# Four megakernel layers: written-out layer norms and a reordered norm-expert loop

## The chip, the cores and the metric

One core of one Trainium2 chip. The metric is the device time of one execution in microseconds; of several runs the median counts.

## The reference

Four layers work on a stream of 4 × 1024 tokens of 128 features (gated delta rule and strain attention among them, each with a mixture of experts behind it). What matters here are two pieces. Layer norms, eight of them:

```python
def _layernorm(x, axis=-1, eps=1e-05):
    m = jnp.mean(x, axis=axis, keepdims=True)
    v = jnp.var(x, axis=axis, keepdims=True)
    return (x - m) / jnp.sqrt(v + eps)      # some with gain and shift behind it
```

And the third layer's experts ("norm experts"): every token goes to its two best of 8 experts. An expert multiplies by a 128 × 256 matrix, adds a bias, norms the 256 values, applies gain, shift and gelu, multiplies back by a 256 × 128 matrix, and the result is weighted and added.

## The kernel before

The stream lies in SBUF with the features on the 128 partitions and the 4096 tokens along the free dimension, in 8 blocks of 512. Every engine's program is written by hand, stage by stage; engines meet through semaphores alone, and a stage ends in a barrier. A float32 product shows as two passes of PE.

**layer_norm** (L126) is called eight times: norm0 to norm3 ahead of layers (L218 writes `normed`), pre1 and pre2 in the transformer block (ACT applies gain and shift at L188), out2 and out3 behind the expert stages (VectorE applies them at L224 and adds to the stream at L227). It runs three loops over the 8 blocks. First PE forms the mean by a product with a matrix of 1/128 (L153), VectorE subtracts it (L199), ACT squares (L179). Then PE sums the squares: the tile of squares is the weight, the moving operand one column (L160), so that the variances of 4096 tokens stand as 128 × 32; ACT takes the root (L182) and five small VectorE operations give 1/std (L118 to L123). Last, VectorE builds a diagonal matrix of 1/std for each block (L206), PE spreads it over the partitions by a product with ones (L169), and VectorE multiplies (L218 or L221). In the mean loop PE runs at most two blocks ahead, as its two banks come free.

**top2_norm_experts** (L795) sorts the tokens into 39 slots of 256 rows, one expert each, by indirect DMAs, and then runs 39 steps, with 8 more for the lag, in a fixed order on each engine, all written out:
- SP loads slot b (12 buffers) when slot b-12 has gone back (L847).
- PE: product of slot b with the first matrix (L872, p_h), transposition of slot b+1 (L862, p_t), turn of the scaled rows of slot b-6 (L884, p_z), product of slot b-7 with the second matrix (L893, p_y).
- VectorE: copy of the transposed slot b+1 (L940), fetch of the expert number and bias add of slot b (L952, "held"), scaling of slot b-6 by 1/std (L964), weighting of the result of slot b-7 (L973, "back"). On every fourth step a reciprocal for four slots (L959).
- ACT: squares of slot b with their sum (L916), on every fourth step the root (L922), gelu of slot b-6 (L930).
- POOL: two indirect DMAs send the result of a slot home (L988).

All PSUM tiles have two buffers; held has nine. Behind the loop the results are loaded in order and added (L901, L904, L978).

Of the kernel before, what the change touches and what calls it, by code (L numbers as in the profile page):

```python
# [14 lines left out]
ACT = mybir.ActivationFunctionType  # L15
ALU = mybir.AluOpType
AX_X = mybir.AxisListType.X

P = 128
# [106 lines left out]
def layer_norm(core, name, source, write, eps, gain=None, shift=None, add=False, group=None):  # L126

    nc, st = core.nc, Stage(core, name)
    with st.ctx:
        centred, squares = st.sb("centred", [P, NBLK, BLK]), st.sb("squares", [P, 2, BLK])  # L130
        flat = centred[:, :, :].rearrange("p n t -> p (n t)")
        std, rstd, eps_col = st.sb("std", [P, TILES]), st.sb("rstd", [P, TILES]), st.sb("eps", [P, 1])
        diag, scaled = st.sb("diag", [P, 2, 4, P]), st.sb("scaled", [P, 2, BLK])
        p_mean, p_var, p_rstd = st.ps("p_mean", [P, 2, BLK]), st.ps("p_var", [P, BLK]), st.ps("p_rstd", [P, 2, BLK])
        (mean_s, centred_s, square_s, var_s, std_s, rstd_s, diag_s, spread_s, scaled_s, out_s, chain_s, eps_s) = (
            st.sem(n) for n in ("mean", "centred", "square", "var", "std", "rstd", "diag", "spread", "scaled",
                                "out", "chain", "eps"))
        block = st.block()

        @block.gpsimd  # L140
        def _(pool):
            nc.gpsimd.memset(eps_col[:, :], eps).then_inc(eps_s, 1)

        @block.tensor
        def _(pe):
            if group is not None:
                for s in group:
                    pe.wait_ge(s, 16)

# [6 lines left out]
            with pe.Fori(0, NB) as b:  # L156
                for u in range(2):
                    pe.wait_ge(square_s, b * 2 + (AHEAD + u + 1))
                    for s in range(4):
                        last = nc.tensor.matmul(p_var[:, bass.ds(b * 8 + (u * 4 + s), 1)],  # L160
                                                squares[:, u, s * P:(s + 1) * P], core.w("mean128")[:, 0:1],
                                                start=True, stop=True)
                    last.then_inc(var_s, 1)

            with pe.Fori(0, NB) as b:
                for u in range(2):
                    pe.wait_ge(diag_s, b * 2 + (AHEAD + u + 1))
                    pe.wait_ge(scaled_s, b * 2 + (AHEAD + u - 1))
                    nc.tensor.matmul(p_rstd[:, u, :], core.w("ones"), diag[:, u, :, :], start=True,  # L169
                                     stop=True).then_inc(spread_s, 1)  # L170

        @block.scalar
        def _(act):
            with act.Fori(0, NB) as b:
                for u in range(2):
                    act.wait_ge(var_s, b * 2 + (AHEAD + u - 1))
                    act.wait_ge(centred_s, b * 2 + (AHEAD + u + 1))
                    act.wait_ge(eps_s, AHEAD + 1)
                    nc.scalar.activation(squares[:, u, :], flat[:, bass.ds(b * T + u * BLK, BLK)],  # L179
                                         ACT.Square).then_inc(square_s, 1)  # L180
            act.wait_ge(var_s, AHEAD + NBLK)
            nc.scalar.activation(std[:, :], p_var[:, 0:TILES], ACT.Sqrt, bias=eps_col[:, :]).then_inc(std_s, 1)  # L182
            if gain is not None and not add:
                with act.Fori(0, NB) as b:
                    for u in range(2):
                        act.wait_ge(scaled_s, b * 2 + (AHEAD + u + 1))
                        act.wait_ge(std_s, AHEAD + 1)
                        nc.scalar.activation(write(b, u), scaled[:, u, :], ACT.Identity, scale=gain,  # L188
                                             bias=shift).then_inc(out_s, 1)

        @block.vector
        def _(dve):
            if group is not None:
                for s in group:
                    dve.wait_ge(s, 16)
            with dve.Fori(0, NB) as b:
                for u in range(2):
                    dve.wait_ge(mean_s, b * 2 + (AHEAD + u + 1))
                    nc.vector.tensor_tensor(flat[:, bass.ds(b * T + u * BLK, BLK)], source(b, u), p_mean[:, u, :],  # L199
                                            ALU.subtract).then_inc(centred_s, 1)  # L200
            dve.wait_ge(std_s, AHEAD + 1)
            newton_rsqrt(Chain(dve, rstd_s), nc, rstd[:, :], std[:, :], p_var[:, 0:TILES], eps)

            def diagonal(b, u):
                dve.wait_ge(spread_s, b * 2 + (AHEAD + u - 1))
                nc.vector.tensor_tensor(  # L206
                    diag[:, u, :, :], core.w("ident").rearrange("p (o t) -> p o t", o=1).to_broadcast([P, 4, P]),
                    rstd[:, bass.ds(b * 8 + u * 4, 4)].rearrange("p (s o) -> p s o", o=1).to_broadcast([P, 4, P]),
                    ALU.mult).then_inc(diag_s, 1)

            with dve.Fori(0, NB) as b:  # L211
                for u in range(2):
                    diagonal(b, u)
                for u in range(2):
                    dve.wait_ge(spread_s, b * 2 + (AHEAD + u + 1))
                    xc = flat[:, bass.ds(b * T + u * BLK, BLK)]
                    if gain is None:
                        nc.vector.tensor_tensor(write(b, u), xc, p_rstd[:, u, :], ALU.mult).then_inc(scaled_s, 1)  # L218
                        continue
                    dve.wait_ge(out_s, b * 2 + (AHEAD + u - 1))  # L220
                    nc.vector.tensor_tensor(scaled[:, u, :], xc, p_rstd[:, u, :], ALU.mult).then_inc(scaled_s, 1)  # L221
                    if add:
                        dve.wait_ge(scaled_s, b * 2 + (AHEAD + u + 1))
                        nc.vector.tensor_scalar(scaled[:, u, :], scaled[:, u, :], gain, shift, ALU.mult,  # L224
                                                ALU.add).then_inc(chain_s, 1)
                        dve.wait_ge(chain_s, b * 2 + (AHEAD + u + 1))
                        nc.vector.tensor_tensor(write(b, u), write(b, u), scaled[:, u, :], ALU.add).then_inc(out_s, 1)  # L227
# [567 lines left out]
def top2_norm_experts(core):  # L795
# [3 lines left out]
    with keep:  # L799
# [22 lines left out]
        with st.ctx:  # L822
# [86 lines left out]
            def _(act):  # L909
                act.wait_ge(eps_s, AHEAD + 1)  # L910
                for b in steps:
                    if b < SLOTS1:
# [11 lines left out]
                    a = b - lag  # L924
                    if 0 <= a < SLOTS1:
                        e = act.value_load(table[0:1, a:a + 1], min_val=0, max_val=experts - 1)
                        act.wait_ge(y_s, AHEAD + a - 1)
                        act.wait_ge(z_s, AHEAD + a + 1)
                        for f in range(2):
                            last = nc.scalar.activation(hidden[:, a % 2, f, :], p_z[:, a % 2, f, :], ACT.Gelu,  # L930
                                                        scale=core.w("L2_g1")[:, bass.ds(e * 2 + f, 1)],
                                                        bias=core.w("L2_s1")[:, bass.ds(e * 2 + f, 1)])
                        last.then_inc(gelu_s, 1)

            @block.vector
            def _(dve):
# [6 lines left out]
                for b in steps:  # L943
                    if b + 1 < SLOTS1:
                        copy_in(b + 1)
# [8 lines left out]
                    a = b - lag  # L954
# [1969 lines left out]
def packing():  # L2924

    return {
        "const": [("ident", P, P), ("ones", P, P), ("mean128", P, P), ("pick8", 8, 8 * P), ("priority", P, 9), ("mean256", P, 15), ("prior", P, P), ("counts", P, 40)],
# [22 lines left out]
def packed(x):  # L2950
# [57 lines left out]
    for l in range(LEVELS - 1):  # L3008
# [29 lines left out]
        "mean128": np.full((P, P), 1.0 / P, np.float32), "pick8": pick8.reshape(8, -1),  # L3038
        "mean256": rep(np.where(np.arange(15) == 7, np.float32(1.0 / 256), np.float32(0.0))), "priority": rep(np.arange(9, 0, -1, dtype=np.float32)), "L1_WA": pad(x["L1_attn_WA"], P).T, "L1_WB": pad(x["L1_attn_WB"], P).T, "L1_WC": x["L1_attn_WC"].T,
# [156 lines left out]
```

## Time and profile before

| | us |
|---|---|
| median of 3 runs (lowest, highest) | 5964.23 (5948.98, 5965.6) |
| the profiled execution | 5963.85 |
| its span | 5962.1 |
| PE, VectorE, ACT, POOL busy | 4335.7, 3243.6, 2705.7, 1971.1 |
| granted TensorE clock, mean | 0.81 |

The stages run one after another, so the page's shares are averages over stages with different limits; the rows below are of the stages that the change touches. Times count from the start of the span. A number behind an operation such as x4 counts instructions that the answer merges into one row; the clock is a share of 2.4 GHz, so 0.50 is the lower of its two levels.

### The profile page before, as it was taken

The page shows a single profiled execution, that of the slowest core. Times are in us where ns is not written, and L with a number is a line of the kernel's source. Part 1 is how long each engine was busy: PE and PEld are TensorE (multiplying, and loading weights), DVE is VectorE, ACT ScalarE, POOL GpSimd, SP SyncE. Part 2 cuts the span into 40 slices and gives each one's busy share as a digit, 9 for nine tenths or more (in the row PEclk, how much of TensorE's full clock was granted, in tenths as well). Part 3 has the DMA queues.
Part 4 walks back from the last instruction along what each step waited for, and adds up shares of the span by engine and source line. Part 5 has one row for each costly group of instructions (what it writes and reads, how often), then busy time and mean ns, then how long its engine had stood idle before and what let it go on. Part 6 is the DMA issues. An engine that isn't in the chain of part 4 may idle for free. (4 is left out here: it accounts for less than half of the span.)

```text
span 5962.1 us, 99092 instructions
## 1 busy us (share of the span) xinstructions
PE 4335.7 (73%) x38809; PEld 2772.5 (47%) x38809; DVE 3243.6 (54%) x4895; ACT 2705.7 (45%) x4141; POOL 1971.1 (33%) x1513
## 2 busy tenths in 40 slices
PE   6897798798799488884867766767666653566668
PEld 2785696587388233333636512223222223453443
DVE  6446545644744377762331377777778762233443
ACT  4323323422522155662335398887889760330111
POOL 3332332432432322102235265655556543230000
PEclk8888888887888689996868888888888775677778
DMA  3000000000000222210202211221212120111000
GB/s 121 2 2 1 1 2 1 1 2 2 1 2 2 79 62 73 75 46 26 73 18 61 97 22 23 42 43 22 43 22 43 30 56 24 41 40 33 0 0 14
DMA packets 154482, 186.44 MB, mean 31 GB/s; under 512 B 79904, under 2 KB 120488, under 8 KB 150600
## 3 DMA queue, kind: packets, MB, share of 16 engines
q1 hardware_dynamic: 142440, 158.10, 10.2%
q0 software_dynamic: 11616, 22.39, 1.1%
q8 instruction: 300, 4.92, 0.3%
q14 instruction: 126, 1.03, 0.1%
HBM read 99.22 MB, written 83.04 MB: 31 GB/s over the span
## 5 line engine op out<-in xcount | busy, mean ns | idle before, releaser
L2187 ACT ACTIVATE strain_soft<-strain_soft,strain_pos 128x1024 f32<-128x1024 f32 x1024 | 1089.2, 1139 | 142.9 <-DVE strain_soft L2005 142.7
L2005 POOL TENSOR_TENSOR strain_soft<-strain_feats 128x1024 f32<-128x1024 f32 x384 | 827.6, 2164 | 642.1 <-PE strain_p_l L2125 628.9
L2125 PE MATMUL strain_p_l<-strain_soft,par_L 128*32 128x512 f32 x4096 | 637.5, 714 | 474.8 <-DVE strain_raw L2218 249.3
L2005 DVE TENSOR_TENSOR strain_soft<-strain_feats,strain_p_f 128x1024 f32<-128x1024 f32 x640 | 752.8, 1213 | 199.0 <-PE strain_p_l L2125 196.0
L1448 ACT ACTIVATE heads_probs<-heads_p 128x512 f32<-128x512 f32 (+3 forms) x768 | 335.5, 489 | 302.2 <-PE heads_p L1346 255.2
L2742 ACT ACTIVATE delta_ysb<-delta_ps 128x256 f32<-128x256 f32 (+1 forms) x384 | 146.9, 383 | 708.3 <-PE delta_ps L2529 617.1
L2125 PEld LDWEIGHTS strain_p_l<-strain_soft,par_L 128*32 128x32 f32 x4096 | 96.0, 118 | 790.7 <-ACT strain_soft L2187 399.7
L2464 POOL TENSOR_TENSOR delta_vT<-delta_vT,par_L0a 128x256 f32<-128x256 f32 x384 | 279.4, 742 | 486.5 <-DVE delta_tt L2823 226.0
L1487 DVE TENSOR_REDUCE heads_tops<-heads_p 128x2 f32<-128x1024 f32 (+3 forms) x384 | 351.2, 953 | 116.1 <-PE heads_p L1369 80.9
L2847 DVE SCALAR_TENSOR_TENSOR delta_acc<-delta_raw,par_L0a,delta_acc 128x1024 f32<-128x1024 f32 x216 | 366.9, 1722 | 25.9 <-ACT delta_acc L2690 20.8
L2440 POOL TENSOR_TENSOR delta_square<-delta_qkT 128x512 f32<-128x512 f32 x128 | 194.9, 1544 | 307.6 <-ACT delta_qkT L2678 307.6
L2831 DVE TENSOR_TENSOR delta_tm<-delta_tm,delta_ps 128x256 f32<-128x256 f32 (+1 forms) x320 | 134.4, 420 | 241.7 <-PE delta_ps L2540 235.4
L2540 PE MATMUL delta_ps<-delta_ysb,delta_tt 64*64 64x64 f32 x4608 | 227.1, 233 | 10.4 <-ACT delta_ysb L2742 1.1
L2529 PE MATMUL delta_ps<-delta_tm,delta_vT 64*64 64x64 f32 x5120 | 212.9, 238 | 16.0 <-DVE delta_tm L2825 14.1
L2550 PE MATMUL delta_ps<-delta_tt,delta_ysb 64*64 64x64 f32 x5120 | 220.3, 225 | 0.0
L2579 PE MATMUL delta_ps<-delta_square,par_L0a 128*128 128x512 f32 x256 | 146.4, 659 | 89.8 <-POOL delta_square L2440 89.8
L1411 PE MATMUL heads_p_o<-heads_probs,heads_value 128*32 128x384 f32 (+3 forms) x1920 | 201.9, 457 | 13.1 <-ACT heads_probs L1448 12.6
L2540 PEld LDWEIGHTS delta_ps<-delta_ysb,delta_tt 64*64 64x64 f32 x4608 | 193.4, 147 | 28.0 <-ACT delta_ysb L2742 28.0
L2529 PEld LDWEIGHTS delta_ps<-delta_tm,delta_vT 64*64 64x64 f32 x5120 | 192.5, 152 | 26.1 <-issue 26.1
L2454 POOL TENSOR_TENSOR delta_dec<-delta_dec,par_L0a 128x512 f32<-128x512 f32 x64 | 80.1, 1271 | 346.8 <-ACT delta_dec L2725 346.8
L2550 PEld LDWEIGHTS delta_ps<-delta_tt,delta_ysb 64*64 64x64 f32 x5120 | 191.3, 142 | 0.0
L1369 PE MATMUL heads_p<-heads_ring 64*128 64x512 bf16 (+3 forms) x768 | 135.5, 350 | 37.0 <-DVE heads_tops L1487 17.9
(537 smaller groups left out, 8993.6 us busy)
## 6 DMA issues: line engine op xcount, KB each, us to landing
strain_band<-bands SPq DMA_DIRECT2D x16, 2048.0 KB, 7.8
heads_ring<-image SPq DMA_DIRECT2D x64, 256.0 KB, 4.0
bands<-strain_weight SPq DMA_DIRECT2D x32, 512.0 KB, 10.2
exp_got<-sent SPq DMA_DIRECT2D x97, 132.0 KB, 2.2
image<-heads_parts SPq DMA_DIRECT2D x48, 256.0 KB, 2.8
sent<-fill SPq DMA_DIRECT2D x26, 396.0 KB, 5.1
results<-heads_taken SPq DMA_DIRECT2D x32, 256.0 KB, 2.0
exp_home<-back SPq DMA_DIRECT2D x16, 512.0 KB, 3.8
```

The lines of the kernel that those rows point to most:

```text
L1411: last = nc.tensor.matmul(p_o[part, lead // 2 * P:], value[:, b % 2, t, head:head + 32], probs[:, g % 3, r, lead::2, :], start=(t == 0), s ...
L1448: nc.scalar.activation(probs[:, g % 3, r, a // P:z // P, :], p_2[:, (2 * j + r) % 3, 0:z - a].rearrange("p (t q) -> p t q", q=P), ACT.Exp, ...
L1487: nc.vector.tensor_reduce(tops[:, :, t, c:c + 1], room[:, :, 0:wide], AX_X, ALU.max).then_inc(free_s, 1)
L2005: neng.tensor_tensor(soft[:, o % FOLD, :], feats[:, group % 2, order(o) + 1:order(o) + 1 + T], of, ALU.subtract).then_inc(sem, 1)
L2125: last = nc.tensor.matmul(p_l[quarter, m % 2, :], core.w("L2a_out")[:, at:at + 32], soft[:, 2 * pair + par, half * BLK:(half + 1) * BLK], ...
L2187: nc.scalar.activation(soft[:, o % FOLD, :], soft[:, o % FOLD, :], ACT.Gelu, bias=pos[:, order(o):order(o) + 1]).then_inc(gelu_s, 1)
L2440: nc.gpsimd.tensor_tensor(square[:, m % 4, :], part, part, ALU.mult).then_inc(nt_s, 1)
L2464: nc.gpsimd.tensor_tensor(bl[g][:, l % 2, :, :], mp[g], core.w("joins")[:, l * HB:(l + 1) * HB].rearrange("p (o t) -> p o t", o=1).to_broa ...
L2529: last = nc.tensor.matmul(v0[g][rows, h, :], bl[g][rows, l % 2, h, :], core.w("ident_half")[rows, :] if l == 0 else tm[g][rows, h, :], sta ...
L2540: last = nc.tensor.matmul(v1[g][rows, h, :], tt[g][rows, h, :], ysb[g][rows, h, :], start=True, stop=True, tile_position=(i * HB, i * HB))
L2550: last = nc.tensor.matmul(v2[g][rows, h, :], ysb[g][rows, h, :], tt[g][rows, h, :], start=True, stop=True, tile_position=(i * HB, i * HB))
L2847: nc.vector.scalar_tensor_tensor(out=acc[:, i % 2, :], in0=raw[:, i % 2, j:j + T], scalar=taps[:, i, j:j + 1], in1=acc[:, i % 2, :], op0=A ...
```

## The change

It has two parts.

The expert loop: at step b VectorE adds the bias of slot b first, then copies in slot b+1, then scales slot b-5 (it was b-6), then weights the result of slot b-7. ACT does the gelu of slot b-6 ahead of the squares of slot b. PE, SP and POOL keep their order.

The layer norm: PE multiplies each block by a matrix "centre" (identity minus 1/128), so that the product is already centred. ACT copies it to SBUF and squares it from PSUM into a second tile. The squares are the moving operand of products with 32 columns cut from "unit" (zero but for one column of 1/128), which add up in one tile of 32 × 128, one row for each tile of 128 tokens. Root and 1/std work on that tile. Spreading is a product of one repeated column of the identity, 32 × 128, with the tile of 1/std, four for each block. VectorE multiplies; where the norm is added to the stream, ACT applies gain and shift (into the tile of centred values, which is then free) and VectorE adds one block later. Rings of products are three deep. All loops are written out. The constants "mean128" and "mean256" (15 columns) give way to "centre" and "unit" (63 columns).

```diff
@@ layer_norm, PE @@
-            with pe.Fori(0, NB) as b:
-                for u in range(2):
-                    pe.wait_ge(centred_s, b * 2 + (AHEAD + u - 1))
-                    nc.tensor.matmul(p_mean[:, u, :], core.w("mean128"), source(b, u), start=True,
-                                     stop=True).then_inc(mean_s, 1)
...
+            for n in range(NBLK + 2):
+                if n < NBLK:
+                    pe.wait_ge(square_s, AHEAD + n - 2)
+                    nc.tensor.matmul(p_c[:, n % ring, :], core.w("centre"), source(n // 2, n % 2), start=True,
+                                     stop=True).then_inc(centre_s, 1)
+                if n >= 2:
+                    m = n - 2
+                    pe.wait_ge(square_s, AHEAD + m + 1)
                     for s in range(4):
...
+                        at = TILES - 1 - (m * 4 + s)
+                        last = nc.tensor.matmul(var, core.w("unit")[:, at:at + TILES], squares[:, m % 2, s * P:(s + 1) * P],
+                                                start=(m == 0 and s == 0), stop=(m == NBLK - 1 and s == 3))
                     last.then_inc(var_s, 1)
...
+            pe.wait_ge(rstd_s, AHEAD + 5)
+            for n in range(NBLK):
+                pe.wait_ge(scaled_s, AHEAD + n - 2)
+                for s in range(4):
+                    tile = n * 4 + s
+                    row = core.w("ident")[0:TILES, tile:tile + 1].to_broadcast([TILES, P])
+                    last = nc.tensor.matmul(p_r[:, n % ring, s * P:(s + 1) * P], row, rstd[:, :], start=True, stop=True)
+                last.then_inc(spread_s, 1)
@@ layer_norm, ACT @@
+            for n in range(NBLK):
+                act.wait_ge(centre_s, AHEAD + n + 1)
+                nc.scalar.activation(centred[:, n, :], p_c[:, n % ring, :], ACT.Copy).then_inc(copied_s, 1)
+                act.wait_ge(var_s, AHEAD + n - 1)
+                nc.scalar.activation(squares[:, n % 2, :], p_c[:, n % ring, :], ACT.Square).then_inc(square_s, 1)
...
@@ layer_norm, VectorE @@
+            for n in range(NBLK + 1):
+                if n < NBLK:
+                    dve.wait_ge(spread_s, AHEAD + n + 1)
                     if gain is None:
...
+                        nc.vector.tensor_tensor(write(n // 2, n % 2), centred[:, n, :], p_r[:, n % ring, :],
+                                                ALU.mult).then_inc(scaled_s, 1)
                         continue
...
+                    dve.wait_ge(moved_s, AHEAD + n - 1)
+                    nc.vector.tensor_tensor(scaled[:, n % 2, :], centred[:, n, :], p_r[:, n % ring, :],
+                                            ALU.mult).then_inc(scaled_s, 1)
+                if add and n >= 1:
+                    to = write((n - 1) // 2, (n - 1) % 2)
+                    dve.wait_ge(moved_s, AHEAD + n)
+                    nc.vector.tensor_tensor(to, to, centred[:, n - 1, :], ALU.add).then_inc(out_s, 1)
@@ top2_norm_experts, ACT: the block of the gelu (a = b - lag) moves ahead of the squares, unchanged @@
@@ top2_norm_experts, VectorE @@
                 copy_in(0)
                 for b in steps:
-                    if b + 1 < SLOTS1:
-                        copy_in(b + 1)
                     if b < SLOTS1:
                         e = dve.value_load(table[0:1, b:b + 1], min_val=0, max_val=experts - 1)
...
                                                 ALU.add).then_inc(held_s, 1)
-                    a = b - lag
+                    if b + 1 < SLOTS1:
+                        copy_in(b + 1)
+                    a = b - lag + 1
                     if 0 <= a < SLOTS1:
                         if a % group == 0:
```

## Rows read from the trace of the kernel before

**Rows 1.** Stretches of all eight norms; one and the sum; columns: busy us per engine, clock.

```profile
core 0: us, PE busy (x) PEld busy (x) DVE busy (x) ACT busy (x) POOL busy (x), PEclk, DMA share, GB/s
...
2947.66:2986.80 39.14, 30.21 (x96) 17.13 (x96) 17.01 (x29) 6.61 (x10) 0.00 (x0) 0.78 0.27 114
...
sum 343.22, PE 253.56 PEld 140.85 DVE 155.20 ACT 67.98 POOL 0.00; mean PE 31.70 PEld 17.61 DVE 19.40 ACT 8.50 POOL 0.00
```

**Rows 2.** Order of time, PE in norm1; columns: start, duration, instruction, [idle before <- releaser].

```profile
2957.61 11.01 PE L160 MATMUL norm_p_var<-par_const,norm_squares 128*128 128x1 f32 x64
...
2971.38 3.77 PE L169 MATMUL norm_p_rstd<-norm_diag,par_const 128*128 128x512 f32 x4 [2.76 <-DVE norm_diag L206]
...
2983.95 1.98 PE L169 MATMUL norm_p_rstd<-norm_diag,par_const 128*128 128x512 f32 x4 [1.61 <-DVE norm_diag L206]
```

**Rows 3.** Stretches: layer two's expert loop; the norm experts' steady steps; their end.

```profile
3190.00:3310.00 120.00, 120.00 (x836) 111.79 (x835) 33.14 (x97) 83.93 (x194) 62.94 (x64) 1.00 0.24 69
5117.46:5319.24 201.78, 127.69 (x550) 107.66 (x550) 72.53 (x191) 83.76 (x212) 59.00 (x60) 0.73 0.13 37
...
5319.24:5355.77 36.53, 21.95 (x108) 19.02 (x108) 10.34 (x35) 12.31 (x25) 17.71 (x18) 0.65 0.05 14
```

**Rows 4.** Waits in the expert loop (5090 to 5355): total us, times, longest.

```profile
PEld exp_p_z L884 <- DVE exp_scaled L964: 97.7, 39, 3.3
```

**Rows 5.** Order of time, all engines, one step of the expert loop.

```profile
5204.65 0.38 PE L862 MATMUL exp_p_t<-par_const,exp_got 128*128 128x128 f32 x2
...
5205.14 0.42 DVE L940 COPY exp_turned_in<-exp_p_t 128x256 f32<-128x256 f32 x1 [0.96 <-PE exp_p_t L862]
5206.02 0.69 DVE L952 TENSOR_TENSOR exp_held<-exp_p_h,par_L 128x512 f32<-128x512 f32 x1 [0.45 <-issue]
5206.24 0.98 POOL L988 DMA_INDIRECT back<-exp_back,exp_got  x1 [0.30 <-issue]
5206.63 0.71 DVE L964 TENSOR_SCALAR exp_scaled<-exp_held,exp_rstd 128x256 f32<-128x256 f32 x2
...
5207.39 0.90 PE L884 MATMUL exp_p_z<-par_const,exp_scaled 128*128 128x128 f32 x4 [2.36 <-DVE exp_scaled L964]
...
5210.04 0.61 DVE L973 TENSOR_SCALAR exp_back<-exp_p_y,exp_got 128x128 f32<-128x128 f32 x2 [2.70 <-PE exp_p_y L893]
```

**Rows 6.** Stretches of the expert loop: PE's groups back to back, twice; two late stretches.

```profile
5137.50:5140.20 2.70, 2.63 (x18) 2.25 (x18) 0.62 (x3) 1.46 (x5) 0.00 (x0) 1.00 0.26 64
5246.60:5251.60 5.00, 4.95 (x18) 4.09 (x18) 0.61 (x2) 1.17 (x4) 0.73 (x1) 0.50 0.12 29
5330.00:5344.00 14.00, 9.94 (x43) 8.76 (x42) 3.71 (x14) 4.09 (x8) 6.89 (x7) 0.50 0.10 31
5345.00:5351.00 6.00, 3.94 (x31) 3.57 (x32) 1.86 (x7) 2.04 (x4) 4.01 (x5) 1.00 0.03 7
```

**Rows 7.** Order of time, VectorE and ACT, a step with the square root.

```profile
5122.50 0.61 DVE L964 TENSOR_SCALAR exp_scaled<-exp_held,exp_rstd 128x256 f32<-128x256 f32 x2
5122.62 0.42 ACT L916 ACTIVATE exp_squares<-exp_held 128x256 f32<-128x256 f32 x1 [1.44 <-DVE exp_held L952]
...
5123.54 1.28 ACT L922 ACT_TABLE_LOAD   x1
...
5126.45 1.02 ACT L930 ACTIVATE exp_hidden<-exp_p_z,par_L 128x256 f32<-128x256 f32 x2
```

**Rows 8.** Order of time, PE, the gathering behind the expert loop: half, then full clock.

```profile
5362.91 3.78 PE L904 MATMUL exp_p_t<-par_const,exp_home 128*128 128x128 f32 x16
...
5388.18 2.05 PE L904 MATMUL exp_p_t<-par_const,exp_home 128*128 128x128 f32 x16
```

**Rows 9.** Groups by line and shape: ACT, then VectorE; columns: busy us, mean ns | idle.

```profile
L496 ACT ACTIVATE route_proj_sq<-route_p_proj 128x512 f32<-128x512 f32 x8 | 4.7, 591 | 0.0
...
L2871 DVE RECIPROCAL delta_rnorm<-delta_norm 128x128 f32<-128x128 f32 x4 | 3.8, 952 | 0.1
...
L2872 DVE TENSOR_TENSOR delta_rnorm<-delta_rnorm,delta_ps 128x128 f32<-128x128 f32 x4 | 1.2, 288 | 0.1
```

**Rows 10.** DMA issues: KB each, median us from issue to landing.

```profile
par_L<-params SPq DMA_DIRECT2D x1, 4625.5 KB, 13.5
```

More of the change, by code:

```diff
@@ L126, in layer_norm @@
 def layer_norm(core, name, source, write, eps, gain=None, shift=None, add=False, group=None):
-    nc, st = core.nc, Stage(core, name)
+    nc, st, ring = core.nc, Stage(core, name), 3
     with st.ctx:
         centred, squares = st.sb("centred", [P, NBLK, BLK]), st.sb("squares", [P, 2, BLK])
[L131 to L137, printed above, removed]
+        std, rstd, eps_col = st.sb("std", [TILES, P]), st.sb("rstd", [TILES, P]), st.sb("eps", [TILES, 1])
+        scaled = st.sb("scaled", [P, 2, BLK])
+        p_c, p_var, p_r = st.ps("p_c", [P, ring, BLK]), st.ps("p_var", [P, BLK]), st.ps("p_r", [P, ring, BLK])
+        var = p_var[0:TILES, 0:P]
+        centre_s, copied_s, square_s, var_s, std_s, rstd_s, spread_s, scaled_s, moved_s, out_s, eps_s = (
+            st.sem(n) for n in ("centre", "copied", "square", "var", "std", "rstd", "spread", "scaled", "moved", "out", "eps"))
         block = st.block()
@@ L182, in _ @@
[L182 to L189, printed above, removed]
+            act.wait_ge(eps_s, AHEAD + 1)
@@ new lines, in _ @@
+            for n in range(NBLK):
[3 more added lines that the diff above has]
+                nc.scalar.activation(squares[:, n % 2, :], p_c[:, n % ring, :], ACT.Square).then_inc(square_s, 1)
+            act.wait_ge(var_s, AHEAD + NBLK)
+            nc.scalar.activation(std[:, :], var, ACT.Sqrt, bias=eps_col[:, :]).then_inc(std_s, 1)
@@ new lines, in _ @@
+            if gain is not None:
+                for n in range(NBLK):
+                    act.wait_ge(scaled_s, AHEAD + n + 1)
+                    if add:
+                        act.wait_ge(copied_s, AHEAD + NBLK)
+                        nc.scalar.activation(centred[:, n, :], scaled[:, n % 2, :], ACT.Identity, scale=gain,
+                                             bias=shift).then_inc(moved_s, 1)
+                    else:
+                        nc.scalar.activation(write(n // 2, n % 2), scaled[:, n % 2, :], ACT.Identity, scale=gain,
+                                             bias=shift).then_inc(moved_s, 1)
@@ L202, in _ @@
[L202 to L216, printed above, removed]
+            dve.wait_ge(std_s, AHEAD + 1)
+            newton_rsqrt(Chain(dve, rstd_s), nc, rstd[:, :], std[:, :], var, eps)
+            dve.wait_ge(copied_s, AHEAD + NBLK)
+            for n in range(NBLK + 1):
+                if n < NBLK:
+                    dve.wait_ge(spread_s, AHEAD + n + 1)
@@ L911, in _ @@
                 for b in steps:
+                    a = b - lag
+                    if 0 <= a < SLOTS1:
+                        e = act.value_load(table[0:1, a:a + 1], min_val=0, max_val=experts - 1)
+                        act.wait_ge(y_s, AHEAD + a - 1)
+                        act.wait_ge(z_s, AHEAD + a + 1)
+                        for f in range(2):
+                            last = nc.scalar.activation(hidden[:, a % 2, f, :], p_z[:, a % 2, f, :], ACT.Gelu,
+                                                        scale=core.w("L2_g1")[:, bass.ds(e * 2 + f, 1)],
+                                                        bias=core.w("L2_s1")[:, bass.ds(e * 2 + f, 1)])
+                        last.then_inc(gelu_s, 1)
                     if b < SLOTS1:
@@ L923, in _ @@
                                                  scale=1.0 / 256).then_inc(std_s, 1)
-                    a = b - lag
[L925 to L933, printed above, removed]
             @block.vector
```

43 lines of the change are left out of this document (3 added, 40 removed).

## The prediction, made before the changed kernel was run

> **What bounds the kernel now.** I read the page first: no engine is busy throughout, so each stage has its own limit, and the two stages that the change touches were read one by one. The busy times of stretches give the eight layer norms: together 343.22 us, in which PE is busy 253.56, DVE 155.20 and ACT 67.98 [rows 1]. No engine is full, and the order of time says why: a norm is three passes in a row (mean, variance, spreading of 1/std), each with a handshake per block. In the second norm the variance ends at 2957.61 + 11.01 = 2968.62, the spreading starts at 2971.38, and its first blocks run at half clock (3.77 us for four passes), its last at full (1.98) [rows 2].
>
> The norm experts' loop (39 steps) is read the same way. From the turn of the first step's scaled rows (5117.46) to that of the 33rd (5319.24) it takes 201.78 us, 6.31 a step, with PE busy 63% and a mean granted clock of 0.73 [rows 3]. The waits name one cause on every step: PE's weight load of the turn (L884) waits for VectorE's scaling (L964), 97.7 us in 39 times [rows 4]. One step shows the chain: PE's turn of the next input starts at 5204.65 for 0.38; DVE copies it in (5205.14), fetches the expert number (0.45 idle), adds the bias (5206.02), scales (5206.63 + 0.71), and only then PE goes on, at 5207.39, after 2.36 idle [rows 5]. The bias add's input had been ready all that time; it stands behind the copy on DVE's queue.
>
> **Part 1, the expert loop.** Scaling is issued one step earlier, the bias add goes ahead of the copy, and ACT's gelu ahead of the squares. No instruction is added, and no DMA is moved. What then limits a step?
> - PE: its four groups back to back took 2.63 at clock 1.00, and 4.95 at 0.50 [rows 6].
> - DVE: from the copy at 5205.14 to the end of the scaling at 5207.34 is 2.20, plus 0.61 for the two scalings of the result and 0.1 for a handover: 2.9 [rows 5].
> - ACT: squares 0.92 (5122.62 to 5123.54), gelu 1.02, and on every fourth step 2.91 for the square root between its two table loads (5123.54 to 5126.45) [rows 7]. (4 × 1.94 + 2.91) / 4 = 2.67; with two handovers of 0.25 a step, an estimate, 3.2.
> - POOL: two indirect DMAs of 0.98 with 0.30 before each, 2.57 [rows 5].
>
> The new waits: held(b+1) on DVE now stands behind back(b-7), so the loop y → back → number → held → copy → next product has 0.7 + 0.45 + 0.6 + 0.4 = 2.2 us on DVE and closes over two steps; at 2.63 per step of PE it isn't the limit. The turn of a step was scaled on DVE a whole step before, so PE meets no wait. The copy of a step now waits for the bias add; PE does the turn and both later groups meanwhile. The square root of a group of four is ready two steps ahead of its first use (it was three), and a group's two table loads (2.91) are covered by the step of slack that the double buffers of p_z and hidden give. If that cover were gone, it would cost at most 2.9 on nine groups, 26 us.
>
> The clock: the wait of 2.36 is what alternates with busy stretches at 0.5. The other expert loop, which has no such wait, has PE busy for all of 120 us at clock 1.00 [rows 3], and 5345 to 5351 stays at 1.00 with PE busy 3.94 of 6.00; against it, 5330 to 5344 stays at 0.50 with 9.94 of 14.00 [rows 6]. Steps of PE work without a gap should rise to full, and I take 3.3 a step, just above ACT's 3.2, between 2.9 (DVE alone) and 4.95 (PE at half clock). 32 × (6.31 - 3.3) = 96 us less.
>
> Ends of the loop. The six first steps each pay about 0.2, as the copy waits for the bias add, but the first turn no longer waits for its scaling, as long again as the later ones (2.36): together some 2 less, both estimates. Until the clock rises I charge 2.5. Behind the 33rd turn the last results took 36.53 [rows 3]; POOL's 2.57 a step for eight steps, and 4 until the first of them, give 25: 11.5 less. Sum 96 + 2 - 2.5 + 11.5 = 107; I take **105**, with bounds of 52 (4.95 a step, tail -6) and 118 (2.95 a step).
>
> One rule speaks against such a tight loop. The scaling pair took 0.61 with POOL idle [rows 7] and 0.71 while POOL issued an indirect DMA, which kept its 0.98 [rows 5]. The Trainium skill (SBUF — State Buffer, Who interferes with whom) says that VectorE's fast SBUF-to-SBUF forms hold a port pair shared with GpSimd for the whole instruction, and that GpSimd, writing descriptors, then blocks fully. The row shows 0.1 on DVE's side only; by the row the sum stays, by the rule it is rival B.
>
> **Part 2, the layer norms.** The centring matrix (identity minus 1/128) replaces the mean product and VectorE's subtraction; ACT copies and squares out of PSUM; the variance goes as 32 rows of one accumulating tile; the spreading is 32 products with a picked row in place of VectorE's diagonals. The loops are written out.
> - First phase: a block costs PE two passes of 512 columns (four took 1.98 at full clock, 3.77 at half, so 0.99 and 1.89 [rows 2]) and eight passes of 128 columns (sixteen took 2.05 and 3.78, so 1.03 and 1.89 [rows 8]). Each of these counts one drain; I take 1.9 at full, 3.6 at half. ACT's two moves of 0.59 [rows 9] stay below that, and the order (product n beside variance n-2) leaves them a block of room. The subtraction on DVE is gone from the path. 8 × 1.9 = 15.2, plus 2.5 for a start at half clock: 17.7, where the second norm took 2968.62 - 2947.66 = 20.96 [rows 1, 2].
> - Middle: 1/std on 32 × 128 needs a reciprocal of 0.95 and four operations of 0.29 [rows 9], 2.1, with the root and handovers 2.8. Before, with smaller operations but a diagonal, 2.76 [rows 2]. Nothing gained.
> - Last phase: eight blocks of eight passes, 8 × 1.0 at full; the gap of 2.8 may lower the clock, 1.5 for that; 0.9 for the first hand-over and the last multiplication of 0.69: 10.4. DVE's multiplications (0.69, as the bias add of the same shape [rows 5]) hide under PE. So 30.9 for a plain norm; one ACT move more, 0.9, for the two of the transformer block, 31.8; in the two that add to the stream DVE's 16 operations of 0.69 are the bound, 11.1 + 1.9 = 13.0, and 33.5 in all.
>
> Sum 4 × 30.9 + 2 × 31.8 + 2 × 33.5 = 254, **89 less** than 343.22. What no row shows is a weight operand that repeats one column and 32-row products: bounded by the passes above at either clock. All at full clock gives 227 (116 less); eight us at half in the first phase and all of the last at half, 306 (37 less). I take the middle, since the rows of norms show both clocks.
>
> The constants grow by 48 columns beside 800 KB; the first product would start 0.1 later. The parameter load issued just ahead of a norm takes 13.5 at most [rows 10] and lands inside even a norm of 30.
>
> **Sum.** The profiled execution took 5963.85 (span 5962.1 and 1.75 around it), 0.4 below the median of 5964.23. 5963.85 - 105 - 89 = **5770**.
>
> **Rivals.**
> - A: PE stays at half clock in the loop, 4.95 a step. For it: 5330 to 5344 [rows 6]; against it: there PE still waited. 52 + 89 less: 5823.
> - B: POOL's two issues, the scaling pair (0.71) and the copy (0.42) exclude each other: 2.57 + 1.13 = 3.7, with a handover 3.9 a step. 32 × 0.6 = 19 back: 5789. POOL's unchanged 0.98 speaks against it.
> - C: the change doesn't do what it says: PE's wait goes over from the scaling to the copy, which now stands behind the bias add, and a step stays near 6. Loop 10 less: 5865. Against it: the copy is a full turn and product group ahead.
> - D: the norms run at half clock, 306 in all: 5822.
> - E, slower: written-out code arrives more slowly than PE runs it. A norm has some 320 PE instructions; the norms would eat up the loop's gain when one takes 42.9 + 105 / 8 = 56 us, from 175 ns per instruction on. At 200 it is 64 us, 8 × 21 - 105 = 64 more: 6028. Against it: sixteen passes and sixteen weight loads of written-out code took 2.05 us, 64 ns each [rows 8].
>
> **How the numbers follow.** Forecast 0.58 (its own range 5735 to 5805), A 0.12, B 0.12, C 0.05, D 0.10, E 0.03. The range from 5735 to 5842 takes in A, B and D, and leaves out C, E and the tails. About 0.3% (18 us) is what a measurement can tell from no change: faster 0.95, same 0.02 (both gains lost), slower 0.03.
>
> **What would show it.** Right: the wait of L884 for the scaling gone from the list of waits; a step of 3.0 to 3.6 at a granted clock near 1; norms of 30 to 34 us, PE without gaps in the first phase; the reciprocal at 0.95. Wrong: a step near 5 at clock 0.5 (A); DMA issues of POOL longer than 0.98 (B); PE waiting for the copy (C); the last phase of a norm at 1.9 per block to its end (D); idle time of PE put down to issue in the norms (E).

## The result, and the profile after

| | before | after |
|---|---|---|
| median, us (4 runs each on one chip) | 5961.05 | 5777.2 |
| ratio after / before, 95% interval | | 0.9697 (0.968 to 0.9713) |
| profiled execution; its span | 5963.85; 5962.1 | 5775.72; 5773.9 |
| eight norms together | 343.22 | 279.99 |
| expert loop, first product to last transfer out | 262.36 | 142.76 |
| stretch between fifth norm and expert loop (no edit in it) | 1693.93 | 1703.63 |

The forecast was 5770, 7 us below the median. The span fell by 188.2: 119.6 in the loop and 63.2 in the norms, with -9.7 in the long stretch and 15.1 in others (each worked out from the table). One of the four executions of the kernel with the new loop alone took 12054.32 at a granted clock of 0.352; the ratio given for that kernel leaves it out.

Busy times of the eight norms, one norm and their sum (columns as in [rows 1]):

```profile
core 0: us, PE busy (x) PEld busy (x) DVE busy (x) ACT busy (x) POOL busy (x), PEclk, DMA share, GB/s
...
2920.55:2955.44 34.89, 31.39 (x144) 22.86 (x144) 7.49 (x13) 10.98 (x18) 0.00 (x0) 0.74 0.33 136
...
sum 279.99, PE 247.46 PEld 181.89 DVE 69.74 ACT 111.91 POOL 0.00; mean PE 30.93 PEld 22.74 DVE 8.72 ACT 13.99 POOL 0.00
```

PE is now busy for 88% of the norms (247.46 of 279.99; before 253.56 of 343.22) and VectorE for less than half of what it was: the handshakes are gone, PE's own time has become the length of a norm. Its order of time in norm1 (the prediction's second norm, and the fourth of the eight in order of time), where [rows 2] stood before:

```profile
2920.55 5.02 PE L152 MATMUL norm_p_c<-stream,par_const 128*128 128x512 f32 x6 [6.77 <-SPq L90]
2925.50 1.06 PE L159 MATMUL norm_p_var<-norm_squares,par_const 128*32 128x128 f32 x8
2926.49 1.12 PE L152 MATMUL norm_p_c<-stream,par_const 128*128 128x512 f32 x2
...
2935.73 2.81 PE L159 MATMUL norm_p_var<-norm_squares,par_const 128*32 128x128 f32 x24
2941.32 13.40 PE L169 MATMUL norm_p_r<-norm_rstd,par_const 32*128 32x128 f32 x64 [2.77 <-DVE norm_rstd L123]
```

Centring (L152) and variance (L159) take turns without a gap. The last row holds what I had missed: 64 spreading products in one stretch of 13.40. The clock of that phase, its first part and the rest:

```profile
2941.32:2942.50 1.18, 1.18 (x8) 1.18 (x9) 0.00 (x0) 0.00 (x0) 0.00 (x0) 0.80 0.00 0
2942.50:2954.72 12.22, 12.21 (x58) 11.92 (x56) 4.82 (x7) 0.00 (x0) 0.00 (x0) 0.50 0.00 0
```

PE is busy for 12.21 of 12.22 us and stays at 1.2 GHz. In each of the eight norms the clock is at 0.50 for the last 9.1 us of this phase or more.

The expert loop: 32 steps from the first turn (L869) to the 33rd, then the end (the counterpart of [rows 3]), and PE's waits in those 32 steps (the counterpart of [rows 4]):

```profile
5081.98:5176.74 94.76, 85.24 (x568) 74.90 (x568) 69.96 (x198) 81.09 (x216) 59.48 (x60) 0.98 0.28 79
5176.74:5201.44 24.70, 13.02 (x93) 11.99 (x91) 9.22 (x30) 10.97 (x23) 17.69 (x18) 0.87 0.07 21
```

```profile
PE exp_p_y L878 <- ACT exp_hidden L903: 8.9, 8, 1.2
PE exp_p_t L847 <- DMA exp_got<-sent: 0.3, 1, 0.3
```

A step is 94.76 / 32 = 2.96. The wait for the scaling is gone from PE's list; what is left is eight waits of the second product (L878) for the gelu, one for each square root. A step with a root, in order of time (the counterpart of [rows 5] and [rows 7]):

```profile
5158.83 1.28 ACT L917 ACT_TABLE_LOAD   x1
...
5160.13 0.30 ACT L917 ACTIVATE exp_std<-exp_total,exp_eps 128x8 f32<-128x8 f32 x1
5160.44 1.28 ACT L903 ACT_TABLE_LOAD   x1
...
5161.22 0.60 PE L869 MATMUL exp_p_z<-par_const,exp_scaled 128*128 128x128 f32 x4
...
5161.74 1.02 ACT L903 ACTIVATE exp_hidden<-exp_p_z,par_L 128x256 f32<-128x256 f32 x2
...
5163.01 1.15 PE L878 MATMUL exp_p_y<-par_L,exp_hidden 128*128 x8 [1.19 <-ACT exp_hidden L903]
...
5165.29 0.60 PE L869 MATMUL exp_p_z<-par_const,exp_scaled 128*128 128x128 f32 x4
```

From turn to turn this step takes 5165.29 - 5161.22 = 4.07. The steps without a root take PE's own time:

```profile
5165.29:5167.85 2.56, 2.56 (x20) 2.34 (x19) 2.07 (x6) 1.66 (x6) 1.96 (x2) 1.00 0.30 82
```

### The profile page after: what moved, and what is told of

It reads as the page before. It is cut to its first block and busy times, and to the rows that moved or that the text cites. A ratio compares the mean times of both kernels' runs of the same rounds, so it can differ in the third digit from the quotient of the medians.

```text
span 5773.9 us, 98069 instructions
## 1 busy us (share of the span) xinstructions
PE 4272.9 (74%) x39193; PEld 2769.3 (48%) x39193; DVE 3154.0 (55%) x4751; ACT 2743.9 (48%) x4218; POOL 1970.4 (34%) x1513
## 5 line engine op out<-in xcount | busy, mean ns | idle before, releaser
L2525 PE MATMUL delta_ps<-delta_ysb,delta_tt 64*64 64x64 f32 x4608 | 229.0, 235 | 10.6 <-ACT delta_ysb L2727 1.1
```

Source lines behind the costliest of these rows:

```text
L2525: last = nc.tensor.matmul(v1[g][rows, h, :], tt[g][rows, h, :], ysb[g][rows, h, :], start=True, stop=True, tile_position=(i * HB, i * HB))
```

## The experiments

**Each half alone.** The first kernel has the new norms and the old `top2_norm_experts`, the second the old norms and the new one.

> The new layer norms with the expert loop as it was before. Theory: the eight norms and the loop are separate stretches of one chain, so their gains add up. Read from the two traces, the eight norms fell from 343 us to some 280, so this kernel should stand 63 us below the one before, at about 5898 (5890 to 5906), its loop step should stay at 6.3 us, and the loop's window at some 262 us. Rival: part of the loop's gain came from the norms (the transposition helper's tables, the state in which TensorE enters the loop); then the loop of this kernel is shorter than 262 us and the time lies below 5885.

Measured: 5875.7, ratio 0.9847 (0.9823 to 0.9871), where 5898 was expected. The norms came out as expected, 279.9 together, and a step at 6.35. The stretch ahead of the old loop, and the loop:

```profile
3350.59:5039.95 1689.36, 1034.41 (x6529) 429.31 (x6529) 1185.20 (x1247) 1277.01 (x1277) 892.41 (x458) 0.79 0.17 36
5039.95:5296.81 256.86, 160.64 (x700) 132.23 (x700) 91.19 (x243) 103.71 (x264) 76.69 (x78) 0.75 0.12 35
```

Both signs of the rival came, a loop below 262 and a time below 5885, but the loop is only 5.5 shorter than with the old norms, at a clock of 0.75 against 0.70: small beside 119.6. Most of the surplus in the profiled execution lies in stretches that no edit touches: 12.3 in the routing behind norm1 (last section), 4.6 in the long stretch, and 7.9 in the rest.

> The new expert loop with the layer norms as they were before. Theory: the gain of the loop is its own, 262.4 us to 142.8 by the two traces, so the time should be about 5842 (5835 to 5850), with a step of 2.96 us and 142 to 144 us from the first product to the last transfer out. Rival: the loop only reaches this step because something of the norms left it alone; then its step stays above 3.3 us and the time above 5855. With the kernel that has the norms alone the two differences should add up to the 184 us of the whole change within 5 us.

Measured: 5852.73, ratio 0.9799 (0.9774 to 0.9825); expected 5842. The loop is what the theory says:

```profile
3399.01:5105.55 1706.54, 1050.03 (x6529) 432.24 (x6529) 1190.01 (x1246) 1277.99 (x1277) 893.85 (x458) 0.78 0.16 35
5105.55:5248.74 143.19, 115.68 (x700) 98.33 (x700) 86.68 (x243) 98.97 (x264) 76.84 (x78) 0.88 0.23 63
```

143.19, with a step of 2.96: the gain of the loop is its own. The 10 us above the forecast are in the long stretch, 1706.54 here against 1693.93 before. The two medians fall by 1.5% and 2.0% of the time before, 3.5% in all, against 3.0% for the whole change: whole times didn't add up within 5 us, the two edited stretches did.

**The spreading over 128 rows.**

```diff
-        rstd = st.sb("rstd", [TILES, P])
+        rstd = st.sb("rstd", [P, P])
...
+            nc.gpsimd.memset(rstd[:, :], 0.0).then_inc(eps_s, 1)
...
-                    row = core.w("ident")[0:TILES, tile:tile + 1].to_broadcast([TILES, P])
+                    row = core.w("ident")[:, tile:tile + 1].to_broadcast([P, P])
...
-            newton_rsqrt(Chain(dve, rstd_s), nc, rstd[:, :], std[:, :], var, eps)
+            dve.wait_ge(eps_s, AHEAD + 2)
+            newton_rsqrt(Chain(dve, rstd_s), nc, rstd[0:TILES, :], std[:, :], var, eps)
```

> The changed kernel, but the products that spread the reciprocal roots contract over all 128 partitions: the tile of reciprocals has 128 rows, 96 of them zero, and the column of the identity that selects a row is taken over 128. Columns, passes and their order stay. In the changed kernel these 32-row products run 12.7 to 14.0 us in each norm without a gap and stay at 1.2 GHz (granted 0.5) to their end. Theory: products over 32 rows do not raise the clock, whatever their share of busy time. Then in this kernel the clock rises within the phase, which falls to 8 to 10 us, and the whole to 5740 to 5752 (8 norms by 3 to 5 us less than 5777). Rival: the short passes of 128 columns, or the pause of 2.8 us ahead of them, keep the clock low; then the phase stays at 13 to 14 us and the time within 5 us of 5777, or some us above it if zeroing the tile is waited for.

Measured: 5723.67, ratio 0.9584 (0.9555 to 0.9612), below the forecast. PE's last phase in the second norm, its clock in two parts, and the sum of the eight norms:

```profile
2927.05 9.04 PE L170 MATMUL norm_p_r<-norm_rstd,par_const 128*128 128x128 f32 x64 [2.77 <-DVE norm_rstd L123]
```

```profile
2927.05:2931.50 4.45, 4.45 (x25) 4.45 (x26) 1.38 (x2) 0.00 (x0) 0.00 (x0) 0.62 0.00 0
2931.50:2936.09 4.59, 4.59 (x41) 4.39 (x40) 3.44 (x5) 0.00 (x0) 0.00 (x0) 1.00 0.00 0
...
sum 246.09, PE 210.24 PEld 145.57 DVE 68.68 ACT 111.78 POOL 0.40; mean PE 26.28 PEld 18.20 DVE 8.58 ACT 13.97 POOL 0.05
```

Same number of products, columns and passes, the same pause of 2.77 ahead: with 128 rows the clock rises within the phase, with 32 it doesn't. The rival (short passes, the pause) is out. The norms lose another 33.9, 4.2 each.

The whole time fell by more than the norms did. Of the 54.4 by which the profiled span is shorter (5719.5 against 5773.9), 24.8 lie in the long stretch, which no edit touches, and 4.3 were lost in the loop and elsewhere; so the ratio of whole times isn't the price of this edit, the row of the norms is. The long stretch here, against 1703.63:

```profile
3343.48:5022.31 1678.83, 1029.95 (x6529) 426.93 (x6529) 1181.77 (x1246) 1277.09 (x1277) 891.25 (x458) 0.80 0.17 36
```

**No square root in the loop.**

```diff
-    nc.scalar.activation(std[:, g, 0:n], total[:, g, 0:n], ACT.Sqrt, bias=eps_col[:, :],
+    nc.scalar.activation(std[:, g, 0:n], total[:, g, 0:n], ACT.Identity, bias=eps_col[:, :],
```

> The changed kernel, but ScalarE takes no square root in the expert loop: the instruction that forms the standard deviation of four slots uses the identity function, so no function table is changed in the loop; this leaves the root out of the computation there, and nothing else. Theory: ScalarE sets the step of the changed loop, 2.96 us, since one step in four carries the root and two table changes, some 2.9 us, and the product behind the gelu waits for it. Then the step falls to TensorE's own busy time of 2.6 to 2.75 us, the loop by 7 to 11 us, the time to 5766 to 5770. Rival: VectorE with the port that it shares with GpSimd, or TensorE itself, sets the step; then it stays at 2.9 to 3.0 and the time within 3 us of 5777.

Measured: 5755.03, ratio 0.9635 (0.961 to 0.966). The 32 steps, and PE's waits in them:

```profile
5068.13:5152.30 84.17, 81.99 (x568) 72.86 (x568) 70.05 (x198) 61.24 (x200) 58.30 (x60) 0.99 0.31 89
```

```profile
PE exp_p_t L847 <- DMA exp_got<-sent: 1.0, 2, 0.6
PE exp_p_y L878 <- ACT exp_hidden L903: 0.9, 1, 0.9
```

The step is 84.17 / 32 = 2.63 and PE is busy for 97% of it. Eight roots cost 94.76 - 84.17 = 10.6, or 1.3 each. The whole time fell by twice that; the long stretch was shorter here as well, so only the loop's rows are taken as the price.

**The loop's three edits, one by one.** Taken back in the changed kernel: the scaling ahead (first), both orders (second), copy and hold alone (third), gelu and squares alone (fourth). The diff shows the first and the third; in the fourth ScalarE's block of the gelu moves behind squares and root as it stands, and the second is third and fourth together.

```diff
-                    a = b - lag + 1
+                    a = b - lag
...
+                    if b + 1 < SLOTS1:
+                        copy_in(b + 1)
...
-                    if b + 1 < SLOTS1:
-                        copy_in(b + 1)
```

> The changed kernel with one edit of the expert loop taken back: VectorE scales for the slot whose product is transposed in the same step, not for the next one; the two new orders (gelu ahead of the squares, hold ahead of the copy) stay. Theory: the step fell from 6.47 to 2.96 us because TensorE no longer waits, in every step, for first product, hold, copy and scaling in one row; then this kernel loses nearly all of it: a step of 4.5 to 6.5 us, 50 to 110 us over 32 steps, 5825 to 5890 in all. Rival: the two orders carry the gain, and the scaling ahead only adds to it; then the step stays below 3.5 us and the time below 5800.

> The changed kernel, but in the expert loop only the scaling one step ahead is new; copy ahead of hold and squares with their root ahead of the gelu, as in the kernel before. Theory: this one edit carries the gain, so the step is 2.9 to 3.4 us and the time 5775 to 5795. Rival: without the new orders ScalarE's root with its two table changes stands ahead of the gelu, and the copy ahead of the hold, on the path of every step; then the step is 3.6 us or more and the time above 5797.

> The changed kernel with only the order of copy and hold on VectorE taken back: the copy of the next transposed slot comes first again. Theory: VectorE is not the bound of the changed step, so the order is worth nothing in the full steps (2.96, within 0.1) and the time stays within 6 us of 5777. Rival: hold first is needed so that the squares start early enough for the root; then the steps with a root grow from 4.0 to 4.5 us or more, and the time by 5 us or more.

> The changed kernel with only the order on ScalarE taken back: squares and root first, gelu after them. Theory: three steps in four TensorE sets the pace (2.56 us), and in the fourth the product waits for the gelu behind a root; with the root directly ahead of the gelu of its own step that wait grows by up to 1 us: a mean step of 2.95 to 3.25 us, 0 to 9 us over the loop. Rival: the order decides the whole step, since each gelu now waits for the hold of the newest slot; then the ordinary step rises from 2.56 to 3.3 us or more, and the time by 20 us or more.

Measured (step: mean of 32, from turn to turn; wait: PE's longest entry in those steps):

| kernel | median, ratio (interval) | step | PE waits for |
|---|---|---|---|
| orders, no scaling ahead | 5827.06, 0.9771 (0.9748 to 0.9794) | 4.59 | scaling, 57.7 |
| scaling ahead, no orders | 5811.47, 0.9738 (0.9708 to 0.9769) | 4.18 | gelu, 33.8 |
| copy first again | 5776.89, 0.97 (0.9678 to 0.9722) | 2.96 | gelu, 10.9 |
| squares and root first again | 5792.52, 0.9721 (0.9699 to 0.9743) | 3.55 | gelu, 22.0 |

Their rows, in this order:

```profile
PE exp_p_z L869 <- DVE exp_scaled L949: 57.7, 33, 2.0
```

```profile
PE exp_p_y L878 <- ACT exp_hidden L915: 33.8, 16, 3.9
```

```profile
PE exp_p_y L878 <- ACT exp_hidden L903: 10.9, 9, 1.4
```

```profile
PE exp_p_y L878 <- ACT exp_hidden L915: 22.0, 9, 2.9
```

Without the scaling ahead PE waits for VectorE in every step, as before the change. But that edit alone isn't enough either (theory 2.9 to 3.4, measured 4.18, on the rival's side): with the root ahead of the gelu the second product waits up to 3.9 at a root. Beside the 6.35 of the kernel with the new norms alone, the two orders take 1.76 off a step by themselves, the scaling ahead 2.17, and all three edits 3.39. The gelu's order turns 4.18 into 2.96 where the copy stays first, and copy or hold first makes no difference once the gelu leads (2.96 both). In the fourth kernel both forecasts miss: ordinary steps stay near 2.56, and root steps grow to 4.8 to 7.5, more than either said.

**A step in hand.** Three buffers of the gelu's output, and the second product two steps behind the turn; then the same with the spreading over 128 rows; then with 16 slots for incoming rows as well.

```diff
-            hidden = st.sb("hidden", [P, 2, 2, SLOT])
+            hidden = st.sb("hidden", [P, 3, 2, SLOT])
...
-                    a = b - lag - 1
+                    a = b - lag - 2
...
-                        act.wait_ge(y_s, AHEAD + a - 1)
+                        act.wait_ge(y_s, AHEAD + a - 2)
...
-    nc, experts, ring, lag, group = core.nc, 8, 12, 6, 4
+    nc, experts, ring, lag, group = core.nc, 8, 16, 6, 4
```

> The changed kernel with one more step between the gelu and the product that reads it in the expert loop: three buffers of the gelu's output in place of two, and the second product two steps behind the transposition instead of one. Theory: a step with a root takes 4.0 us, not 2.56, because TensorE has no step in hand when ScalarE is 2.9 us late; with one in hand the root steps shrink to 3.0 or less and the mean step falls to ScalarE's own 2.67 (4 x 1.94 + 2.91 over 4) or TensorE's, 2.6 to 2.75, 7 to 11 us less over 32 steps, one drain step of some 2 us more: 5766 to 5774, if the stages that the edit does not touch take their time of before. Rival: handovers on ScalarE, or VectorE's wait for the root, hold the root step; then it stays at 3.8 to 4.2 and the mean step at 2.9 to 3.0.

> Both edits on the changed kernel: spreading products over 128 partitions and one more step between gelu and second product. Theory: the stages add up; norms 246 us in all, loop 134 to 137 us from the first product to the last transfer out, 41 to 43 us below the changed kernel in these stretches together. Rival: VectorE or PSUM contention eats up the gain of the shorter last phase or of the step; then the norms stay above 255 us or the loop above 141.

Measured: 5789.11, ratio 0.9694 (0.9669 to 0.9719), and 5735.16, ratio 0.9612 (0.9568 to 0.9656). The loop got slower, 3.20 and 3.14 a step, 150.4 in all in the second kernel, while its norms kept their 246.7. PE's waits in the first:

```profile
PE exp_p_t L847 <- DMA exp_got<-sent: 14.6, 12, 3.1
PE exp_p_t L847 <- ACT exp_hidden L903: 1.6, 1, 1.6
```

Neither forecast had this: the rival of the second kernel named a loop above 141, but by contention, which no row here shows. The wait for the gelu at L878 is gone as meant, and a new one, for incoming rows, takes its place: a slot of rows is filled again only when its results have left, now one step later.

> The kernel with both edits (products spread over 128 partitions, one more step between gelu and second product), and 16 slots in place of 12 for the rows read ahead in the expert loop. With 12, TensorE's turn waited 24.9 us of a 102 us stretch for the rows' transfer, which is issued only when the slot's results of 12 steps ago have left, one step later than in the changed kernel. Theory: the loop with one step in hand was slow for that reason alone; with 16 slots the wait is gone, the mean step is 2.6 to 2.8 us and the loop 133 to 138 us from first product to last transfer out (150 with 12 slots). Rival: the transfers themselves are the limit, or ScalarE's root holds the step whatever stands in hand; then the step stays at 2.95 or more and the loop above 142.

Measured: 5718.24, ratio 0.9587 (0.956 to 0.9615). The loop from first product to last transfer, and the same 32 steps:

```profile
5018.33:5151.46 133.13, 110.52 (x700) 96.29 (x700) 84.58 (x243) 97.99 (x264) 77.05 (x78) 0.87 0.23 68
```

```profile
5041.98:5124.34 82.36, 81.44 (x562) 73.70 (x562) 67.87 (x196) 78.93 (x212) 56.34 (x57) 0.98 0.28 82
```

A step of 2.57 with PE busy for 99% of it: the root is hidden, and the loop is at PE's own time. By whole times this kernel and the one with the spreading alone can't be told apart (0.9587 and 0.9584), but its loop is 11 us shorter (133.13 against 144.16). Both beat the changed kernel.

**The changed kernel once more.**

> The changed kernel itself once more, beside the two above. Theory: the stages that no edit touches differ from execution to execution, above all the 1,700 us between the fifth norm and the expert loop (1679 to 1707 us in the profiled executions so far, at mean granted clocks of 0.796 to 0.775), so this run may come out up to 20 us away from 5777, with norms of 280 us and a loop of 143 us as before. Rival: these differences belong to the edits; then this stretch takes 1703 to 1704 us again, as in the first profile of this kernel.

Measured: 5779.18, ratio 0.9686 (0.9664 to 0.9708); norms 279.7, loop 143.5. The long stretch was 1704.22, as in the first profile, which is what the rival says. Against the rival stands the kernel with the copy first, whose edit lies behind that stretch:

```profile
3350.58:5034.36 1683.78, 1032.73 (x6528) 430.88 (x6529) 1180.44 (x1246) 1276.88 (x1277) 891.23 (x458) 0.80 0.17 36
```

The code ahead of it and in it is the changed kernel's, yet it took 20 us less in the execution that was profiled (5747.39); four other executions of that kernel took 5769.56 to 5784.23. The other kernels whose edits lie behind the stretch took 1685.55 to 1708.52 for it. So it differs by some 25 between executions of the same code ahead of the loop; that it does so between executions of one kernel fits the times above but was not read, as one execution of each was profiled, and why isn't settled.

## Why the prediction was right, and where it was wrong

**The direction and the mechanism of the loop: right.** The wait for the scaling is gone, PE rose to full clock, and the scaling ahead is needed for it (4.59 without). The sum was 105, measured 119.6. One count was off: 5319.24 in [rows 3] is the 32nd turn, not the 33rd, which is the second row here (kernel before, PE in order of time):

```profile
5319.24 0.66 PE L884 MATMUL exp_p_z<-par_const,exp_scaled 128*128 128x128 f32 x4 [2.25 <-DVE exp_scaled L964]
...
5324.60 1.11 PE L884 MATMUL exp_p_z<-par_const,exp_scaled 128*128 128x128 f32 x4 [1.76 <-DVE exp_scaled L964]
```

So a step was 201.78 / 31 = 6.51 (32 steps: 207.14, 6.47), and the tail 31.2, not 36.5. The sum hardly changes, since what is counted in one leaves the other: 32 x (6.47 - 3.3) = 101 and 6. Measured they are 112.4 (207.14 - 94.76) and 6.5.

**The step of 3.3: mis-sized.** The term was ScalarE's 2.67 plus two handovers of 0.25. ScalarE was busy for 81.09 / 32 = 2.53 a step, and its idle time was no handover of its own but a wait for PE's turn:

```profile
L903 ACT ACTIVATE exp_hidden<-exp_p_z,par_L 128x256 f32<-128x256 f32 x64 | 32.6, 560 | 11.9 <-PE exp_p_z L869 11.8
```

Three steps in four were PE's 2.56 (the forecast's row said 2.63), and the fourth about 4.0. That also fells the claim that the two table loads "are covered by the step of slack": the cover was only partial. Of the 8 × 2.91 = 23.3 that the roots cost ScalarE, 10.6 reached the loop (the forecast's price without any cover was 26, for nine groups). Cover comes only with a step in hand and slots to feed it, 82.36 for 32 steps. "ACT's gelu ahead of the squares" had no term of its own; without it the step is 3.55.

**First and middle phase of the norms: right.** PE's first phase took 15.8 to 18.6 (17.7 forecast for all), the middle 2.61 to 2.78 (2.8).

**Last phase: wrong.** "8 × 1.0 at full; the gap of 2.8 may lower the clock, 1.5 for that" took the clock to rise, and it didn't: 12.7 to 14.0 of PE where the forecast has 8 + 1.5, nearly all of it at 1.2 GHz. That is the sign the forecast gave for rival D, but only half of D came: the first phase rose to full. The norms gave 63 instead of 89, and the whole miss of 26 is here: from the first spreading product to the end of the norm the eight took 118.6 together where the forecast has 90.2, and the other phases were 2.6 shorter than forecast. The cause is the 32-row operand, which the forecast bounded but took at the middle. With 128 rows the sum is 246, near the 254 of the forecast; in the two norms that add to the stream, VectorE's 16 operations are then the bound, as the forecast said: 31.6 and 33.4 against 33.5.

The Trainium skill (TensorE: Matmul & The Clock Gate, What's actually happening) has it that the clock is held down by default and released by recent activity. In the last phase of a norm the trace agrees where 128 rows are at work and not where 32 are: 12.21 of 12.22 us busy, and no release. It isn't the rows alone, though: the routing behind norm1, whose products are over 128 rows, kept PE busy for 30.17 of 30.17 us in the kernel before, at 0.50 to its end (last section).

**Rivals.** A (half clock in the loop): 0.98 granted, no. B (POOL and VectorE exclude each other): the steps of 2.56 hold two issues, and the rows of both in those 32 steps are

```profile
L973 POOL DMA_INDIRECT back<-exp_back,exp_got x60 | 59.5, 991 | 62.2 <-DVE exp_back L958 44.4 <-issue 17.8
L949 DVE TENSOR_SCALAR exp_scaled<-exp_held,exp_rstd 128x256 f32<-128x256 f32 x64 | 21.4, 375 | 0.3
```

An issue keeps its 0.99, and a pair of scalings takes 21.4 / 32 = 0.67, against 0.61 with POOL idle [rows 7]: 0.06 a step. By the rule that the forecast named for B (the Trainium skill, SBUF — State Buffer, Who interferes with whom) GpSimd would have been held up where the scaling holds the shared ports; its 0.98 before [rows 5] and 0.99 now show no such thing here. C: PE's wait for the copy doesn't appear. E: PE runs the written-out norms without idle time put down to issue.

**The total.** 5770 against 5777: 15 more from the loop, 26 less from the norms, and 5 from stretches that no term covers (15.1 - 9.7). It is near because two misses have opposite signs; that the sum came within 7 is luck.

## What to carry to other kernels

Before a product is cut down to few rows, look at the clock it runs at: padding 32 rows to 128 with zeros costs PE no pass and took a third off this phase (13.40 to 9.04). When a wait on every step is removed, look next at the rare long item on the engine that had slack (here the root, one step in four); and when a step of depth is added to hide it, look at the rings whose slots come free later, as the 12 slots here had to become 16. Compare kernels by the stretches that were edited: here others moved by some 25 us, most of what the 128 rows were worth.

## What the runs showed of the hardware that was not expected

- Steady work on 32 rows didn't raise PE's clock: 12.2 us at 1.2 GHz, where the same passes over 128 rows ran the second half of their 9.04 us at 2.4 GHz.
- The stage behind a norm can run at another clock than before though its code is the same. The routing behind norm1 does the same work in 44.36 or 32.42; kernel before, changed kernel, and the one with 128 rows:

```profile
2986.81:3031.17 44.36, 41.39 (x146) 32.62 (x147) 0.92 (x5) 9.29 (x19) 1.15 (x5) 0.52 0.00 0
```

```profile
2955.44:2987.86 32.42, 29.45 (x146) 20.69 (x147) 0.92 (x5) 9.29 (x19) 1.15 (x5) 0.71 0.00 0
```

```profile
2936.81:2981.17 44.36, 41.39 (x146) 32.64 (x147) 0.92 (x6) 9.29 (x19) 1.15 (x5) 0.52 0.00 0
```

The difference is the clock, 0.71 against 0.52. In the changed kernel it goes up and down between its two levels (first two rows), in the other two it stays down, though PE is busy throughout and its products are over 128 rows (third row, kernel before):

```profile
2962.25:2965.87 3.62, 3.62 (x33) 3.62 (x33) 0.00 (x0) 1.08 (x2) 0.00 (x0) 0.96 0.00 0
2965.87:2969.40 3.53, 3.53 (x8) 1.37 (x7) 0.00 (x0) 1.09 (x2) 0.00 (x0) 0.52 0.00 0
```

```profile
3001.00:3031.17 30.17, 30.17 (x109) 23.88 (x108) 0.00 (x0) 6.51 (x12) 0.00 (x0) 0.50 0.00 0
```

So the changed kernel got 12 us here that no term foresaw, and the spreading over 128 rows gives them back. The other profiled kernels mostly follow the norm ahead: 31.92 to 32.42 behind a norm that ends on 32 rows, 43.29 to 44.36 behind one that ends on 128. But the kernel without the square root, whose norm is the changed one, took 38.68, so the end of the norm isn't all that decides. Why the clock rises behind a norm that ended at 1.2 GHz was not tried.
